# An FFN's complex product with three real products instead of four, in a fused transformer layer

**Trace summary.** One profiled execution on the slowest core, in us unless ns is written; L12 is line 12 of the kernel. 1 busy time (PEld: TensorE's weight loads), 2 busy tenths in 40 slices (PEclk: granted clock), 3 DMA queues, 4 the chain that ended last, 5 costly groups with the idle time before them and its releaser, 6 DMA issues.

```text
span 520.3 us, 11310 instructions; the slowest of 8 cores (516.3 to 520.3 us)
## 1 busy us (share of the span) xinstructions
PE 482.3 (93%) x3928; PEld 227.0 (44%) x3928; DVE 375.6 (72%) x619; ACT 279.2 (54%) x324; POOL 169.2 (33%) x118
## 2 busy tenths in 40 slices
PE   0869999999999999999999999999999999998995
PEld 0534444444444444444444444444444444443442
DVE  0093368677776877677777777767876777999986
ACT  0215865555555555464554555645455565677633
POOL 8100223333223233332332333323233332443350
PEclk9979999999999999999999999999999999999999
DMA  6999864544553556445444544554444344355333
GB/s 78 171 172 176 179 151 103 142 95 130 141 139 77 132 142 141 101 126 142 112 117 120 140 100 126 142 113 118 117 123 122 83 122 121 103 130 165 93 81 122
DMA packets 82806, 65.14 MB, mean 125 GB/s; under 512 B 67776, under 2 KB 68288, under 8 KB 82752
## 3 DMA queue, kind: packets, MB, share of 16 engines
q1 hardware_dynamic: 75984, 51.17, 37.2%
q0 software_dynamic: 6768, 13.26, 16.6%
HBM read 44.63 MB, written 16.78 MB: 118 GB/s over the span
## 4 chain that ended last, share of the span: by engine, by line
PE 45%; DVE 28%; issue 17%; ACT 4%; DMA 4%; DVEq 1%; POOL 1%; ACTq 0%; SPq 0%; POOLq 0%
PE pW L413 14%; PE pW L464 11%; DVE st L756 7%; DVE xb L751 6%; PE pW L444 6%; DVE xr L751 5%; PE pS L423 5%; PE pW L478 5%; ACT EX L615 3%; DVE attn L741 3%; DMA XT<-xt 3%; PE pW L398 2%; DMA dmask_s<-dmask 1%; DVE EX L728 1%; DVE VB L720 1%
## 5 line engine op out<-in xcount | busy, mean ns | idle before, releaser
L615 ACT ACTIVATE EX<-pS,shift 128x2048 bf16<-128x2048 f32 x96 | 188.6, 1965 | 108.3 <-PE pS L423 108.3
L361 POOL TENSOR_TENSOR xb<-x,beta_b 128x1024 f32<-128x1024 bf16 x32 | 68.3, 2135 | 213.1 <-DVE x L812 203.8
L413 PE MATMUL pW<-XT,wq_sb 128*128 128x512 bf16 x512 | 122.2, 384 | 0.4 <-DMA wq_sb<-wq 0.4
L478 PE MATMUL pW<-wo_sb,attnT 128*128 128x512 bf16 x496 | 116.7, 380 | 0.0
L369 POOL TENSOR_TENSOR xr<-xr,bo_b 128x1024 f32<-128x1024 f32 x32 | 75.5, 2360 | 95.4 <-DVE EX L728 95.4
L728 DVE TENSOR_TENSOR EX<-EX,mask_s 128x2048 bf16<-128x2048 bf16 x64 | 80.5, 1257 | 6.3 <-ACT EX L615 6.2
L751 DVE TENSOR_TENSOR xb<-pW,xb 128x512 f32<-128x512 f32 x62 | 42.6, 687 | 57.0 <-PE pW L464 57.0
L602 ACT ACTIVATE QT<-pW,bq_sb 128x512 bf16<-128x512 f32 x64 | 44.0, 687 | 72.5 <-PE pW L413 70.9
L478 PEld LDWEIGHTS pW<-wo_sb,attnT 128*128 128x128 bf16 x496 | 45.3, 98 | 59.4 <-issue 12.7
L413 PEld LDWEIGHTS pW<-XT,wq_sb 128*128 128x128 bf16 x512 | 46.4, 98 | 50.7 <-issue 5.6
L444 PEld LDWEIGHTS pW<-VB,EX 128*128 128x128 bf16 x1512 | 50.3, 97 | 31.7 <-issue 30.1
(11 more groups left out here) (67 smaller groups left out, 281.8 us busy)
## 6 DMA issues: line engine op xcount, KB each, us to landing
xr<-x SPq DMA_DIRECT2D x32, 512.0 KB, 3.9
y<-xb SPq DMA_DIRECT2D x31, 512.0 KB, 3.3
XT<-xt POOLq DMA_DIRECT2D x32, 256.0 KB, 3.7
wq_sb<-wq POOLq DMA_DIRECT2D x8, 256.0 KB, 20.0
wo_sb<-wo POOLq DMA_DIRECT2D x4, 512.0 KB, 35.1
bo_b<-bo SPq DMA_DIRECT2D x1, 512.0 KB, 11.5
beta_b<-beta SPq DMA_DIRECT2D x1, 512.0 KB, 5.5
y<-xb SPq DMA_DIRECT2D x2, 256.0 KB, 2.1
```

The source lines that it names most:

```text
L361: gp.tensor_tensor(xb[:, r1 % 4 * D:(r1 % 4 + 1) * D], x1[:, r1 % 2 * D:(r1 % 2 + 1) * D], beta_b, ALU.add).then_inc(gp_b, 1)
L413: i = pe.matmul(p, wq_sb[:, t * 1024 + c * 128:t * 1024 + (c + 1) * 128], rhs_x(g, c), start=c == 0, stop=c == 7)
L478: i = pe.matmul(ps, attnT[:, p % 2 * D + c * 128:p % 2 * D + (c + 1) * 128], wo_sb[:, half * 4096 + c * 512:half * 4096 + (c + 1) * 512], ...
L615: act.activation(EX[:, e0:e0 + 2048], pS, AF.Exp, bias=shift).then_inc(act_e, 1)
```

**Timings so far.**

- median of 3 runs: 522.67 us (522.11 to 523.23)
- the profiled execution: 522.24 us, span of its slowest core 520.3 us
- TensorE busy: 482.3 us (93%), 3928 matmuls
- VectorE busy: 375.6 us (72%)
- ScalarE busy: 279.2 us (54%)
- GpSimd busy: 169.2 us (33%)
- busy in 260 to 320 us: TensorE 59.00, VectorE 45.19, ScalarE 32.83
- busy in 440 to 480 us: TensorE 38.61, VectorE 37.21, ScalarE 28.09
- mask product, 128 x 2048 bf16, 200 to 400 us: 27 times, 1211 ns each
- VectorE's output normalisation, 128 x 1024 f32, 200 to 400 us: 14 times, 806 ns each
- TensorE's granted clock, 20 to 30.8, 30.8 to 37, 37 to 44 us: 0.96, 0.53, 1.00

**Computes.**

```python
# x: (16, 2048, 1024)
q, k, v = x @ Wq + bq, x @ Wk + bk, x @ Wv + bv
probs = softmax(q . k over the window)          # 128 keys to either side
attn = (probs @ v) @ Wo + bo
x = layernorm(x + attn)
x_real, x_imag = split(x, 2, axis=-1)
out_real = x_real @ W_real.T - x_imag @ W_imag.T + bias_real
out_imag = x_real @ W_imag.T + x_imag @ W_real.T + bias_imag
x = layernorm(x + concat([out_real, out_imag]))
```

**Modification.**

- For tiles 0 to 23 the FFN is made of three products of four matmuls each. With the sum xs = x_real + x_imag: H = xs W_real, out_real = H - x_imag (W_real + W_imag), out_imag = H + x_real (W_imag - W_real). Two new weight tiles hold wd = wit - wrt and wsn = witn - wrt. The first two products go to the banks of the two halves, H to bank 1.
- VectorE adds the two transposed halves at the start of the turn (x_sum), then adds the two private products with one operation over 1024 columns, and H to both halves with another, reading H twice.
- LN2's statistics of a tile move to the turn after, ahead of its next residual; ScalarE normalises all outputs but the last tile's, and the store is a turn later. For tiles 24 to 31 the FFN stays as it was, and turn 28 also does the statistics and output of tile 23.
- The block mask is the first load of the sync queue; VectorE's first V copy goes ahead of the gate products; gexp lies in xb's space.

```diff
...
 SEQT = 16
 NG = 8
 Q_END = NT - 4
+K3 = Q_END - 4
+XW = 1536
 EPS = 1e-5
 SHIFT = -32.0
 KTW = 18 * 128
...
     wrt = sb("wrt", 2048, BF16)
     wit = sb("wit", 2048, BF16)
     witn = sb("witn", 2048, BF16)
+    wd = sb("wd", 2048, BF16)
+    wsn = sb("wsn", 2048, BF16)
     XT = sb("XT", 2 * 4096, BF16)
     QT = sb("QT", 2 * 4096, BF16)
     KT = sb("KT", 2 * KTW, BF16)
...
     dmask = sb("dmask_s", 512, BF16)
     ident = sb("ident_s", 128, BF16)
     gb = sb("gb", 576, BF16)
-    gexp = sb("gexp", 8192, BF16)
+    gexp = xb.bitcast(BF16)
 
 
     pS = nc.alloc_psum_tensor("pS", [128, 2048], F32).ap()
...
             G = [(("G", n), (n,)) for n in range(4)] if i == 0 else []
             wlist += S[:1] + G + A[:1] + Q[:1] + A[1:] + S[1:2] + Q[1:2] + V + O[:1] + S[2:] + K + Q[2:] + O[1:]
         elif i < Q_END:
-            F = [(("F", 2 * r + k), (2 + k,)) for k in range(2)]
+            F = [(("F", 2 * r), (2,)), (("F", 2 * r + 1), (3,)), (("H", r), (1,))]
             O = [(("O", 2 * o + k), (k,)) for k in range(2)]
             wlist += S[:1] + A[:1] + Q[:1] + A[1:] + Q[1:] + S[1:2] + F + S[2:] + O[:1] + V + K + O[1:]
         else:
...
               (("T", 0), (6,)), (("O", 2 * N2), (7,)), (("O", 2 * N2 + 1), (2,)), (("O", 2 * N1), (3,)),
               (("O", 2 * N1 + 1), (4,)), (("F", 2 * N3), (5,)), (("F", 2 * N3 + 1), (0,)), (("T", 1), (6,)),
               (("F", 2 * N2), (1,)), (("F", 2 * N2 + 1), (7,)), (("F", 2 * N1), (2,)), (("F", 2 * N1 + 1), (3,))]
-    empties = {"G": dve_w, "Q": act_w, "K": act_w, "V": dve_w, "F": dve_w, "O": dve_w, "A": dve_n, "S": act_e, "T": dve_w}
+    empties = {"G": dve_w, "Q": act_w, "K": act_w, "V": dve_w, "F": dve_w, "O": dve_w, "A": dve_n, "S": act_e, "T": dve_w, "H": dve_w}
     wpos, wbank, wempty, wfree = {}, {}, {}, {}
     filled = 0
     count = {act_w: 0, dve_w: 0, dve_n: 0, act_e: 0}
...
 
     order = []
     for i in range(NT):
-        order += [(2, i - 4)] * (i >= 4) + [(1, i - 2)] * (i >= 2)
+        order += [(2, i - 5)] * (5 <= i <= Q_END) + [(2, i - 4)] * (i >= Q_END) + [(1, i - 2)] * (i >= 2)
     order += [(2, N4), (1, N2), (1, N1), (2, N3), (2, N2), (2, N1)]
 
 
     ACT_X1 = [N3, N2]
-    ACT_OUT = list(range(Q_END - 4, N1))
+    ACT_OUT = list(range(N1))
 
     def x1_done(t):
         if t in ACT_X1:
...
 
         @blk.sync
         def _(sp):
+            sp.dma_start(dmask, dmask_d).then_inc(d_dmask, 16)
             sp.dma_start(bq_sb, bq_d).then_inc(d_const, 16)
             sp.dma_start(bk_sb, bk_d).then_inc(d_const, 16)
             sp.dma_start(bv_b, ap(bv_d, 0, [[0, 128], [1, 128]])).then_inc(d_const, 16)
             sp.wait_ge(d_xt[3], 16)
-            sp.dma_start(dmask, dmask_d).then_inc(d_dmask, 16)
             sp.dma_start(mask, mask_d).then_inc(d_mask, 16)
             sp.dma_start(ident, ident_d).then_inc(d_ident, 16)
 
...
                 sp.wait_ge(*x1_done(r))
                 if r >= 2:
                     sp.wait_ge(pe_w, wpos[("F", 2 * (r - 2) + 1)] + 1)
-                sp.dma_start_transpose(ap(x1T, r % 2 * D, [[2 * D, 128], [128, 8], [1, 128]]),
+                sp.dma_start_transpose(ap(x1T, r % 2 * XW, [[2 * XW, 128], [128, 8], [1, 128]]),
                                        x1[:, r % 2 * D:(r % 2 + 1) * D]).then_inc(d_x1t[r % 2], 16)
 
             def store(r):
...
                     load_r(s + 1)
                 if s >= Q_END:
                     attn_t(p)
-                if r >= 0:
+                if 5 <= s <= Q_END:
+                    store(s - 5)
+                if s >= Q_END:
                     store(r)
             x1_t(N3)
             store(N4)
...
                 if 0 <= r1 < NT:
                     if i == 3:
                         gp.wait_ge(d_beta, 16)
+                        gp.wait_ge(pe_w, wpos[("G", 3)] + 1)
                     gp.wait_ge(*x1_done(r1))
                     if i < NT:
                         gp.wait_ge(dve_m, 2 * i + 1)
...
                         pe.wait_ge(d_x1t[r % 2], (r // 2 + 1) * 16)
                     else:
                         pe.wait_ge(*emptied(("T", 1)))
-                    if r == 0:
-                        pe.wait_ge(*emptied(("G", 3)))
-                        pe.wait_ge(dve_g, 6)
                 p = take_w(("F", 2 * r + half))
                 for c in range(8):
                     if half == 0:
                         w = wrt if c < 4 else witn
                     else:
                         w = wit if c < 4 else wrt
-                    i = pe.matmul(p, x1T[:, r % 2 * D + c * 128:r % 2 * D + (c + 1) * 128],
+                    i = pe.matmul(p, x1T[:, r % 2 * XW + c * 128:r % 2 * XW + (c + 1) * 128],
                                   w[:, c % 4 * 512:(c % 4 + 1) * 512], start=c == 0, stop=c == 7)
                 i.then_inc(pe_w, 1)
+
+            def ffn3(r):
+
+
+                pe.wait_ge(d_x1t[r % 2], (r // 2 + 1) * 16)
+                if r == 0:
+                    pe.wait_ge(*emptied(("G", 3)))
+                    pe.wait_ge(dve_g, 8)
+                x0 = r % 2 * XW
+                for u, xc, w in ((("F", 2 * r), 512, wsn), (("F", 2 * r + 1), 0, wd), (("H", r), 1024, wrt)):
+                    if u[0] == "H":
+                        pe.wait_ge(dve_xs, r + 1)
+                    p = take_w(u)
+                    for c in range(4):
+                        i = pe.matmul(p, x1T[:, x0 + xc + c * 128:x0 + xc + (c + 1) * 128],
+                                      w[:, c * 512:(c + 1) * 512], start=c == 0, stop=c == 3)
+                    i.then_inc(pe_w, 1)
 
             def wo(p, half):
                 if half == 0:
...
                     else:
                         q_proj(q[1])
                         scores(s, 1)
-                        ffn(r, 0)
-                        ffn(r, 1)
+                        ffn3(r)
                         scores(s, 2)
                         wo(o, 0)
                         v_tile(take_w(("V", t)), 0, t).then_inc(pe_w, 1)
...
                         q_out(q[1])
                         ex(s, 1)
                         ex(s, 2)
-                        n_ln += 1
-                        rstd(r, dve_v2, mv2, ln2, rs2, act_r2, n_ln)
+                        if r >= 1:
+                            n_ln += 1
+                            rstd(r - 1, dve_v2, mv2, ln2, rs2, act_r2, n_ln)
+                            out_norm(r - 1)
                     if j == 0:
                         k_out(g + 1)
                     for n in q[2:]:
                         q_out(n)
                 else:
+                    if s == Q_END:
+                        n_ln += 1
+                        rstd(r - 1, dve_v2, mv2, ln2, rs2, act_r2, n_ln)
+                        out_norm(r - 1)
                     ex(s, 1)
                     ex(s, 2)
                     n_ln += 1
...
             for b0, n in ((0, 2), (17 * 130, 4), (35 * 130, 2)):
                 v.memset(ap(VB, b0, [[2 * VBW, 128], [65, n], [1, 64]]), 0.0)
             v.memset(ap(VB, 64, [[2 * VBW, 128], [65, 72]]), 1.0).then_inc(dve_i, 1)
+            v.wait_ge(d_const, 3 * 16)
+            v_out(0, 4)
             v.wait_ge(gp_i, 1)
             v.wait_ge(d_gates, 16)
             v.wait_ge(d_dmask, 16)
             gate_products(1)
-            v.wait_ge(d_const, 3 * 16)
-            v_out(0, 4)
             for n in range(4, 8):
                 gate_out(n)
             gate_products(0)
...
             def f_residual(r, half):
                 residual(("F", 2 * r + half), xb, r % 4, half, gp_b, r + 1)
 
+            def x_sum(r):
+                v.wait_ge(d_x1t[r % 2], (r // 2 + 1) * 16)
+                x0 = r % 2 * XW
+                v.tensor_tensor(x1T[:, x0 + 1024:x0 + 1536], x1T[:, x0:x0 + 512], x1T[:, x0 + 512:x0 + 1024],
+                                ALU.add).then_inc(dve_xs, 1)
+
+            def f_residual3(r, shared):
+
+                b0 = r % 4 * D
+                if shared:
+                    u = ("H", r)
+                    v.wait_ge(*emptied(("F", 2 * r + 1)))
+                    src = strided(u, 0, [[0, 2], [1, 512]])
+                else:
+                    u = ("F", 2 * r + 1)
+                    v.wait_ge(gp_b, r + 1)
+                    src = strided(("F", 2 * r), 0, [[512, 2], [1, 512]])
+                v.wait_ge(pe_w, wpos[u] + 1)
+                out = ap(xb, b0, [[4 * D, 128], [512, 2], [1, 512]])
+                v.tensor_tensor(out, src, out, ALU.add).then_inc(dve_w, 1 if shared else 2)
+
             def f_stats(r, half):
                 if half == 0 and r >= 1:
                     v.wait_ge(dve_v2, r)
-                i = stats(("F", 2 * r + half), xb, r % 4, half, st2)
+                i = stats(("H", r) if r < K3 else ("F", 2 * r + half), xb, r % 4, half, st2)
                 if half == 1:
                     i.then_inc(dve_st, 1)
                     v.wait_ge(dve_st, stat_count(2, r))
...
                     if r < 0:
                         masked(s, 1)
```

(28 more changed lines are left out.)

**Predicted.** TensorE was taken to set the pace, VectorE close behind, both ending near 13.8 us a turn. From 522.7 us, less 19 (turns) and 3.5 (start), plus 1.6 (turn 28), it forecast 501.5 us, range 498 to 507.

**Outcome.** Run time went down by 3.2%.

The changed kernel took 505.62 us (median of 4 runs, 505.0 to 507.39) against 522.67 us for the kernel before beside it: ratio of the means 0.9679, 95% interval 0.9651 to 0.9707. One execution of the kernel before beside this result (541.8 us) and two beside the experiments (547.5 and 596.1 us) were in the slow state, in which cores show a lower granted clock, and no median or ratio here counts them.

A forecast was written before the change was run, and what follows sets the result against it.

The forecast's parts named there:

- way to the other side: Steady turns: ScalarE's added work delays the next exponentials, each turn loses its gain plus 0.1 us: 524 us; slower 0.02.
- gain per turn: In 24 steady turns: both engines end near 13.8 us instead of 14.60, 0.8 us a turn, 19 us in all.
- TensorE bound: In steady turns: four fewer matmuls per tile save TensorE 0.86 us of a 14.60 us turn, 20.8 us in all.
- VectorE loop: First FFN products' end to the norm: VectorE 8.7 us, before 9.4, plus 5.2 of TensorE, written as 13.85 a turn.
- The start: Before the first turn: loading the block mask first cuts TensorE's 4.4 us wait, giving 3 to 4 us.
- the gates' own load: At the start: the next limit once the block mask is loaded first, after a gain of 3 to 4 us.
- Turn 28: Turn where VectorE is the limit: it takes the two late statistics, 1.6 us lost.

**Why the prediction was right in direction and a little too low.**

The forecast was 501.5 us (498 to 507); the kernel took 505.6, from 522.7 before, which is inside the range. (The forecast's own terms, 522.7 - 19 - 3.5 + 1.6, add up to 501.8; and those of its way to the other side, a loss of 0.1 us a turn, to 523.2 and not 524.)

**The main cause.** The kernel is faster because turns 4 to 27, in which TensorE sets the pace, take 345.3 us instead of 359.7. With four products kept and the rest of the change in place these turns take 353.2 us. VectorE, rid of the output normalisation (0.81 us a turn), is now free when the last output projection ends, and the second attention product no longer waits for its norm. That is 6.5 us; how much of it belongs to the statistics that moved to the next turn was not measured apart. The three-product form then brings 7.9 us more. Its 96 matmuls are worth 24 x 0.86 = 20.7 us; nearly all of the rest is lost to two new waits of TensorE, each measured by taking it away. With x_sum (the addition of the two transposed halves) moved out of VectorE's chain ahead of the norm, the turns took 336.9 us and the kernel 497.9; with H (the shared third product) read ahead of the second mask product, so that its bank is free for the last output projection, they took 341.5 us and the kernel 501.7. 20.7 - 8.4 - 3.9 is 8.4, close to the 7.9 measured. The two edits were not run together; as an estimate, a turn would then be 14.27 - 0.86 = 13.4 us, and the kernel about 494 us (VectorE's loop, 8.5 us with H read early, less 0.33, plus 5.2, is 13.4 too). Around the turns, the earlier start gave 4.5 us on the mean of the cores and turns 28 to 30 took back 1.5 to 2.5.

**Where the estimate failed: the gain per turn.** The prediction took 0.8 us a turn, 19 us in all, from a TensorE bound (14.60 - 0.86 = 13.74) and a VectorE loop (8.7 + 5.2) that it rounded to the same 13.8 us. Measured were 13.97 us in an ordinary turn, 0.63 less than before, and 14.4 us less over all 24 turns. The work itself was sized rightly: the 12 matmuls take 2.69 us, 0.22 each; VectorE's residual over 1024 columns takes 1.222 us (1.23 forecast), x_sum 0.40 (0.36). The loop was right too: from the first residual's start (308.25 us) to the end of the norm (316.99) the trace has 8.74 us, with 5.23 us of TensorE up to the next residual, 13.97 together. But 8.7 + 5.2 is 13.9 and not the 13.85 written, which alone takes 2 of the 19 us away. And TensorE's bound was wrong: it kept the old wait for the norm in. With that wait gone TensorE alone would need 13.4 us, so the two limits didn't happen to be equal; there was one loop, in which TensorE waited for VectorE in two places. The prediction named the loop to the norm, and counted x_sum as load, but didn't ask what its place costs; the bank that the new third product shares with the last output projection stood in it nowhere.

**The turns before were not all alike, and this was missed.** Of four turns, the one behind a K product took 14.27 us and not 14.60, because VectorE had caught up: in the trace of core 1, TensorE waits 0.23 us or more for the norm in every turn of the other kinds from turn 6 on, and in none of this kind. That turn had nothing to gain from VectorE's relief, and fell only to 13.97, 0.30 us. The forecast took an ordinary turn's gain times 24.

**The durations came out as sized.** The Trainium skill, page "VectorE: DVE Perf Modes", section on the TRN2 errata, gives (N + 151) / 0.96 ns for a two-tensor addition of N fp32 elements; as an estimate from it, 1024 columns take 1224 ns, and the trace has 1222, with one operand in PSUM. The same page of the Trainium skill, on what auto-detection checks, lets a two-source operation process two elements at a time if every tensor has 16 bits and a step of one; the trace agrees, x_sum with 512 bf16 columns takes 0.40 us where the fp32 residual of 512 takes 0.69. The errors above came from the order, not from these figures.

**ScalarE's added work cost nothing in turns 4 to 27.** The feared way to the other side was an exponential delayed by the output normalisation (1.241 us plus its small steps). In the changed kernel ScalarE still waits for scores 25 times in 13 turns, 1.0 us each on average, and with x_sum moved, turns fell to 13.64 us with all of ScalarE's work in place. In turn 28 the feared thing does happen, as told below.

**The start was sized about right, its form not.** The prediction gave it 3 to 4 us. The early mask and the V copy ahead of the gate product, alone on the old kernel, gave 3.9 us (517.9 from 521.9). The stall at the gates, 4.4 us, is gone, and with it the stretch behind it in which TensorE's granted clock was 0.50, the level of 1.2 GHz; it is 1.00 there in that run. The prediction expected the gates' own load to be the next limit. It was the landing of the x tiles and query weights, which differs between cores: the first exponential comes between 34 and 41 us in that run, and between 35 and 43 in the changed kernel, where it was 41 to 45. So the slowest core gains less than the mean. Why one core's tiles land later than another's is open.

**Turn 28**, the first without projections of a next group, was forecast at +1.6 us; turns 28 to 30 together measured +1.5 on six cores and +2.5 on two. The forecast's reason fits the trace, where VectorE is the limit of this turn and does the late statistics ahead of its first norm, but no run took them away. The 1.0 us more is a clock effect: ScalarE's output of tile 23 puts off the second exponential (5.24 us after the first, 3.04 before), TensorE waits 1.8 us for it, and on those two cores the granted clock is at its lower level, 0.50, for the 3.4 us that follow. The kernels with x_sum moved and with four products have the same stretch, on four cores each, and there too exactly on those that take 1.0 us more.

So the mechanism was right and the result is not luck, but the errors partly cancel: the turns gave 4.6 us less than forecast, the start 1.0 us more.

**What to carry to other kernels.**

When a change trades matmuls for vector work, don't stop at the busy sum of each engine: list, for each new or moved operation, the matmul that waits behind it, and put the operation after every one that a matmul waits for. Here moving a 0.4 us addition by a few places was worth 7.7 us, as much as the saved products brought in the first place. Before adding up a bound, take out the waits that the change removes, and look whether the turns are alike. When a new product takes a bank, check when its reader frees it against the next product of that bank; and read starts of successive matmul groups, not only the table of waits, to find gaps of a few tenths of a microsecond.

**What the runs showed that was not expected.**

A wait of TensorE of 0.22 us, 18 times, stood in no row of waits, because the modelled end of the matmul before it reached over the gap; only the distance of starts (0.68 us against 0.45) told it.

A pause of TensorE of 1.8 us in turn 28, which VectorE's chain hides on the other six cores, cost 1.0 us on two, because there the granted clock fell to 0.50 for 3.4 us behind it.

And the landing of the first tiles differs from core to core and from one execution to the next, although all cores run the same program on data of the same size. With the mask's load in front, the fourth x tile landed within 7.0 us over the cores in one profiled execution (14.4 to 21.4) and within 2.7 in another (15.4 to 18.1); before it was 2.6. So whether the early load widens the spread is not shown.
